# Four graph layers on one core: in the third layer, the first head's row of maxima ahead of the second head's products, and its stack transfers in two groups

**Profiler page.** One profiled execution on the slowest core, in us unless ns is written; L12 is line 12 of the kernel. 1 busy time (PEld: TensorE's weight loads), 2 busy tenths in 40 slices (PEclk: granted clock), 3 DMA queues, 4 the chain that ended last, 5 costly groups with the idle time before them and its releaser, 6 DMA issues.

```text
span 3100.4 us, 48803 instructions
## 1 busy us (share of the span) xinstructions
PE 2623.8 (85%) x15413; PEld 1092.0 (35%) x15413; DVE 2261.0 (73%) x6636; ACT 1568.6 (51%) x1685; POOL 1554.0 (50%) x786
## 2 busy tenths in 40 slices
PE   2888978889888898888988898887988879888897
PEld 1233352333533234332343323433334333433334
DVE  4786768777587866868758686686866868668775
ACT  0573625745357553565445554454644646357361
POOL 1464715656246562556525565254743547346471
PEclk9998999989899898989999899898999989999898
DMA  2021000210002100101002010020100210002100
GB/s 82 1 55 38 5 2 14 48 42 1 8 10 47 42 1 8 40 18 40 1 8 48 17 33 1 8 55 19 24 1 8 55 24 19 1 8 48 35 8 8
DMA packets 55358, 72.29 MB, mean 23 GB/s; under 512 B 15472, under 2 KB 34544, under 8 KB 55088
## 3 DMA queue, kind: packets, MB, share of 16 engines
q1 hardware_dynamic: 52016, 65.78, 9.2%
q10 hardware_dynamic: 3072, 3.15, 0.5%
HBM read 10.03 MB, written 4.19 MB: 5 GB/s over the span
## 4 chain that ended last, share of the span: by engine, by line
issue 37%; POOL 29%; PE 21%; DVE 6%; ACT 5%; POOLq 0%; ACTq 0%; DVEq 0%; DMA 0%
POOL maps L500 15%; PE ps L1593 4%; POOL parts L482 4%; PE ps L1296 3%; POOL maps L482 3%; PE ps L1306 3%; PE ps L1282 2%; ACT maps L587 2%; PE ps L1244 2%; POOL rstd L450 2%; POOL hn L482 2%; PE ps L1332 1%; PE ps L1220 1%; DVE maps L967 1%; PE ps L1210 1%
## 5 line engine op out<-in xcount | busy, mean ns | idle before, releaser
L500 POOL TENSOR_TENSOR maps<-maps,mask_t 128x1024 f32<-128x1024 f32 x304 | 643.3, 2134 | 235.6 <-ACT maps L661 234.9
L661 ACT ACTIVATE maps<-ps,bias 128x1024 f32<-128x1024 f32 x512 | 565.2, 1113 | 342.8 <-PE ps L1481 251.1
L1029 DVE SCALAR_TENSOR_TENSOR maps<-ps,ew,mask_t 128x1024 f32<-128x1024 f32 x336 | 405.8, 1273 | 34.3 <-PE ps L1349 34.3
L1050 DVE CUSTOM_DVE_ANT_0 junk<-ps,block_n,mhalf 128x512 bf16<-128x512 f32 x512 | 358.0, 747 | 59.2 <-issue 58.2
L1448 PE MATMUL ps<-arena 96*128 96x512 bf16 x896 | 353.2, 400 | 55.7 <-DMA arena<-parts 29.2
L1050 DVE CUSTOM_DVE_ANT_0 junk<-ps,block_n 128x512 bf16<-128x512 f32 x512 | 330.4, 687 | 59.1 <-issue 57.8
L967 DVE SCALAR_TENSOR_TENSOR maps<-ps,nlim_t 128x1024 f32<-128x1024 f32 x256 | 298.2, 1205 | 89.2 <-PE ps L1282 89.1
L1481 PE MATMUL ps<-arena 97*128 97x512 bf16 x1024 | 348.7, 386 | 0.0
L587 ACT ACTIVATE maps<-maps 128x1024 f32<-128x1024 f32 x256 | 268.3, 1056 | 150.4 <-DVE maps L967 146.3
L1229 PE MATMUL ps<-block_t,ident_b 128*128 128x512 bf16 x984 | 237.9, 393 | 87.1 <-DVE mv L838 87.1
L450 POOL TENSOR_TENSOR rstd<-mv,neg_half 128x4 f32<-128x4 f32 x96 | 95.6, 1010 | 419.0 <-DVE mv L838 419.0
(11 more groups left out here) (254 smaller groups left out, 4360.9 us busy)
## 6 DMA issues: line engine op xcount, KB each, us to landing
arena<-gsum SPq DMA_DIRECT2D x56, 512.0 KB, 5.4
arena<-parts SPq DMA_DIRECT2D x672, 32.0 KB, 2.0
maps<-in_adj SPq DMA_DIRECT2D x1, 4096.0 KB, 12.9
xin<-in_x SPq DMA_DIRECT2D x8, 512.0 KB, 3.9
out_x<-xr SPq DMA_DIRECT2D x8, 512.0 KB, 3.2
arena<-parts ACTq DMA_DIRECT2D x96, 32.0 KB, 2.0
wqkv<-in_L_gnn_w_qkv SPq DMA_DIRECT2D x1, 192.0 KB, 4.8
ffn<-in_L_gnn_w SPq DMA_DIRECT2D x2, 64.0 KB, 3.4
```

Source lines behind the costliest of these rows:

```text
L500: gated.by(gp.tensor_tensor(tile, tile, mask_t[:, n % NT, :], ALU.mult))
L661: p2_ready.by(act.activation(maps[:, n % 8, :].rearrange("p (a n) -> p a n", a=2), ps[:, 2 * (n % 2):2 * (n % 2) + 2, :], ACT.Sigmoid, bia ...
L1029: made1_ready.by(ve.scalar_tensor_tensor(made1[:, 2 * (k % RING1) + odd, :], ps[:, 2 * (h % 2):2 * (h % 2) + 2, :].rearrange("p a n -> p ( ...
L1050: nat_used.by(ve.tensor_tensor_reduce(junk[:, k % 3, :], ps[:, 6 + k % 2, :], block_n[:, it, half * HALF:(half + 1) * HALF], -1.0, half_mi ...
```

**Starting point.**

| | before |
|---|---|
| median of 3 runs | 3102.18 us (3093.28 to 3103.3) |
| the profiled execution | 3102.21 us, span 3100.4 us |
| TensorE (PE) products | busy 2623.8 us, 85% of the span |
| VectorE (DVE) | 2261.0 us, 73% |
| ScalarE (ACT) | 1568.6 us, 51% |
| GpSimd (POOL) | 1554.0 us, 50% |
| transfers `arena<-parts` from ScalarE's queue | 96 of 32 KB, median 2.0 us from issue to landing |
| the same from SyncE's queue | 672 of 32 KB, 2.0 us |
| granted TensorE clock, mean | 0.929 of full speed |

**Reference program.**

```python
h = jnp.maximum(_layernorm(x, axis=-1), 0.0)
# L2_gnn:
qkv = jnp.einsum('fnc,ck->fnk', h, w_qkv)
q, k, v = jnp.split(qkv, 3, axis=-1)              # then reshaped to (F, N, H=8, D=16)
scores = jnp.einsum('fnhd,fmhd->fhnm', q, k) / jnp.sqrt(D)
scores = jnp.where(adj > 0, scores, -1e9)
attn = jax.nn.softmax(scores, axis=-1)
t = jnp.einsum('fhnm,fmhd->fnhd', attn, v).reshape(F, N, C)
x = _layernorm(h + t, ln1_g, ln1_b)
...
```

**Change tried.** On TensorE the first head's `max_row(0)` now follows natural product 15. Before, it followed product 17. Of the eight products ahead of the loop, four (16 to 19) stood before the first score tile; now all eight follow it. VectorE's order follows suit: `row_out(0)` follows maximum 15. On ScalarE's queue, head 1's transfers are split: the ten that read high or middle parts are issued without waiting for the low parts, and the two that read low parts follow. Nothing is added or left out in the computation.

```diff
@@ ScalarE
-                act.wait_ge(parts_ready.sem, parts_ready.at(b, 2))
-                for t, pair in enumerate(TERMS2):
-                    for side in range(2):
-                        copy_stack(act, 1, t, DH1, side, pair[side], DH1, 1)
+                for low in range(2):
+                    if low:
+                        act.wait_ge(parts_ready.sem, parts_ready.at(b, 2))
+                    else:
+                        act.wait_ge(part_h.sem, part_h.at(b, 4))
+                        act.wait_ge(mid_ready.sem, mid_ready.at(b, 2))
+                    for t, pair in enumerate(TERMS2):
+                        for side in range(2):
+                            if (pair[side] == 2) == bool(low):
+                                copy_stack(act, 1, t, DH1, side, pair[side], DH1, 1)
@@ VectorE
-                for k in range(2 * NT + 2):
+                for k in range(2 * NT):
                     row_max(k)
                 row_out(0)
-                for k in range(2 * NT + 2, 2 * NT + LEAD):
+                for k in range(2 * NT, 2 * NT + LEAD):
                     row_max(k)
@@ TensorE
-                for k in range(2, 2 * NT + 2):
+                for k in range(2, 2 * NT):
                     natural_scores(k)
                     if k == NT:
                         sum_values()
                 max_row(0)
-                for k in range(2 * NT + 2, 2 * NT + 4):
-                    natural_scores(k)
                 pe.wait_ge(stack[0].sem, stack[0].at(b, 32 * len(TERMS2)))
                 pe.wait_ge(ones_row.sem, ones_row.at(b, 16))
                 pe.wait_ge(parts_ready.sem, parts_ready.at(b, 2))
                 scores2(0, 0)
                 scores2(0, 1)
-                for k in range(2 * NT + 4, 2 * NT + LEAD):
+                for k in range(2 * NT, 2 * NT + LEAD):
                     natural_scores(k)
```

**After the run.** New time over old: 1.0042, so close to no change.

With the change the kernel took 3113.49 us (median, 3111.65 to 3115.53) against 3102.74 us (3092.76 to 3106.09) in the same job: ratio 1.0042, 95% interval 1.0028 to 1.0056. It is slower, by 8.7 to 17.4 us; 3090 us was forecast, in a range of 3080 to 3101 us. The profiled execution's span is 3113.2 us.

What follows compares the result with a forecast made beforehand. VectorE's sixteen row maxima of head 0, then transfers, were taken to set the pace behind the third layer's projections; 1.3 to 1.5 us a batch, 10 to 12 us over eight batches, gave 3090 us, range 3080 to 3101.

Steps and rivals of the forecast that it cites:

- Product 16 gains nothing, the loop opens earlier: Ahead of the tile loop: product 16 starts near 274.6 instead of 274.32, the loop near 280.0 instead of 281.5.
- 1.5 us at product 24: At the loop's opening in the first batch: 1.5 us earlier, taken as perhaps 1.3 to 1.5 us a batch.
- an average stack wait of 3.5 us: Wait for head 1's stack: 3.5 us on average over nine occurrences, against 4.25 us in the first batch.
- the early transfers don't hold the new order up: Head 1's stack: twelve issues end near 271.2, the last lands near 272.7, before product 16 at 274.6.
- The loop is dense work with an unchanged order, so I expect an earlier opening to pass through: Loop over score tiles: the earlier opening, 1.3 to 1.5 us a batch, lasts to the batch's end.
- The rival: First loop tiles at half speed: 4 us a batch lost against 1.5 won, about 3122 us; slower by over 0.3%: 0.07.
- denser: TensorE's start ahead of the loop, without the 4.25 us stack wait; it might no longer bring the higher clock.

**Why the prediction was wrong.**

**The main cause.** Faster by 12 us was forecast, and the kernel took 3113.49 us against 3102.74. It is slower because TensorE's clock stays at its lower level, 1.2 GHz, for 6.0 us longer a batch in the mean (22.2 us against 16.2), into the loop over the score tiles. The second row of maxima (head 1's, made in the middle of the loop's first head) then comes 1.2 us later in the mean; summed over eight batches that is 9.5 us, beside 12.8 us by which the span grew. With products of no use put only between the products of the new order, the changed kernel fell from 3113 to 3096 us, though work was added; the low stretch shrank to 13.7 us. With such products behind products 20 to 23 (four a batch) the kernel before took 3097.5 us, so that the two orders were level. What is shown is that the clock makes the loss in this stretch and that filling takes the whole loss away. That the 9.5 us reach the end one for one is not shown: in batches 2 to 6 nothing of the later second rows was left at the end of the batch.

**The order carries it, the transfers do not.** With the new order alone the kernel was slower by a ratio of 1.0031, as with the whole change within the intervals. With the early transfers alone it was faster, 3079.08 us, ratio 0.9906. The two parts do not add up: behind a row, a copy and a whole score tile, product 16 (head 1's first, which needs the stack) can't use a stack that lands earlier.

**Product 16 gains nothing, the loop opens earlier: right, but too large.** The forecast was 1.5 us at product 24, which opens the loop, from the row and the tile no longer queueing behind a wait of four microseconds. In the first batch it was 1.25 us, in the mean of the eight 0.56 us. The forecast scaled the first batch's 1.5 us by an average stack wait of 3.5 us "over nine occurrences"; eight of these are product 16's, 3.65 us in the mean, and one is a weight load's. Nor is the gain in proportion to the wait: in the last batch, where the wait was 1.9 us, the loop opened 1.6 us later than before. It also held that the early transfers don't hold the new order up: the last leaves ScalarE's queue by 270.23, and product 16 starts at 275.25.

**"The loop is dense work with an unchanged order, so I expect an earlier opening to pass through": wrong, and this is the step that failed.** The earlier opening was lost within ten microseconds, as TensorE entered the loop at the lower clock. What was won at product 24 (0.56 us a batch in the mean) had become 1.2 us lost by the second row. In the first batch of the kernel before, products 16 to 19, the row, the score tile and products 20 and 21 followed one another almost without a gap, TensorE was busy for 5.57 of 6.00 us, and the clock came back at the end of that. With the change, the score tile and two products are close together, and then come six products at VectorE's pace, two in 1.40 us, where two in a row start 0.43 us apart. TensorE is busy for 3.96 of 5.00 us by the records. All of this ran at 0.50 of full speed, and so did the first six microseconds of the loop.

**The rival was named and priced too low in chance.** The forecast did say that the denser start might not bring the clock back before the loop opens, with 4 us a batch lost and 3122 us in all. All ways of being slower by over 0.3% together were given 0.07. From product 24 to the second row the first batch took 10.01 us instead of 7.69, so the loss was 2.3 us, not 4, against 1.25 won. By its words the forecast took "denser" from the missing wait. The 4.25 us in which TensorE waited for the stack were taken away, yet the work behind them became less dense, because what had been interleaved with the products was taken out from between them. The two kinds of batch in the kernel before (six with a low stretch of 13.7 us, two with 23.9 us) were there to be read as well: the same instructions already entered the loop at the lower clock in a quarter of the batches.

The Trainium skill, page "TensorE: Matmul & The Clock Gate", section "What's actually happening", puts it so: "the default state is throttled, and activity releases the throttle". By that, this case's traces agree: with useless work in the waits behind the tile the clock was low for 13.7 us a batch instead of 22.2. Its section "HAM oscillation — how this bites in real kernels" blames gaps in which TensorE waits for a transfer. This case differs: the one such gap of a batch (4.25 us in the first) was removed by the change and the clock came back later. In the first batch of the kernel before, the clock had also fallen at 266.1 us, 4 us ahead of that gap, while TensorE waited 0.2 to 0.6 us at a time for VectorE. So the gap was not what held the clock down; filling the short waits for VectorE was enough to bring it back.

**What stays open.** With only the row moved (products 16 to 19 left ahead of the tile), the second row came 1.0 us earlier than before and the kernel was still slower, ratio 1.0027. So most of the loss can come about without a later second row. Likewise the two filled variants of the change won 12 us at the second rows and only 5 to 6 us of span (7 to 9 us by the ratios). The rest is lost or won between 100 and 365 us after a batch's first stack transfer. The lower clock has a part in it: outside the stretch treated here it was granted for 314 us of the whole execution before, 340 us with the change, 346 us with only the row moved, and 334 and 341 us with the fills. These figures do not follow the sizes of the losses, though (3.3 us of the change's 12.8 are not covered by the second rows, 17 us with only the row moved). What decides those later stretches was not tested.

**What to carry to other kernels.**

Where TensorE works at a low clock ahead of a long dense loop, ask of a reordering what it does to the density of the last microseconds ahead of that loop, not only when the loop opens. Here filling between the products that wait for VectorE did all the work, and two more products ahead of them added nothing. Read every batch and not the first alone. Try the parts of a change apart; here the early transfers alone were worth 0.9%, the new order alone cost 0.3%, and both together cost 0.4%. A fill of a few useless products in waits that exist is a cheap test of whether the clock is the cause; put it into both kernels.

**What the runs showed of the hardware that was not expected.**

- Useless work made the kernel faster: six products of 256 columns a batch, 48 in all, took 3113 us to 3096 us.
- With the clock at 0.50, a product of 512 columns is recorded with 0.61 to 0.63 us and the next starts 0.43 us behind; at 1.00 it is 0.38 to 0.39 and 0.22. So the busy time by the records (3.96 of 5.00 us in the stretch before the loop) overstates how much was done where products come one by one or in pairs: a pair is recorded with 1.23 us, and in a row each takes 0.43 us.
- The same instructions in the kernel before had low stretches of 13.7 us in six batches and of 23.9 us in two. A place some 355 us behind the second batch's first stack transfer, which no variant touches, ran at 0.57 of the clock with only the row moved and at 0.86 with the whole change.
- The clock fell to 0.50 without a long wait: in the first batch of the kernel before at 266.1 us, and none of TensorE's waits between 262 and 266 us was over 0.6 us.
